# A 12-stage decoder: four inner layers as straight code with late stages in another order, causal attention scores as pairs of 64-row products

### Which function is being tuned?

```python
def _L1_xattn_ref(...):                       # the four inner layers, H = 16, hd = 8
    for l in range(4):
        h = rmsnorm(x, n1[l])
        qkv = h @ Wqkv[l].T + bqkv[l]
        q, k, v = jnp.split(qkv, 3, axis=-1)
        q = apply_rope(split_heads(q, H), cos, sin)
        k = apply_rope(split_heads(k, H), cos, sin)
        v = split_heads(v, H)
        o = merge_heads(sdpa(q, k, v, causal_bias)) @ Wo[l].T + bo[l]
        x = x + o
        h2 = rmsnorm(x, n2[l])
        qc = split_heads(h2 @ Wq_c[l].T, H)
        kc, vc = jnp.split(memory @ Wkv_c[l].T, 2, axis=-1)
        x = x + merge_heads(sdpa(qc, split_heads(kc, H), split_heads(vc, H), cross_bias)) @ Wo_c[l].T
        h3 = rmsnorm(x, n3[l])
        x = x + jax.nn.silu(h3 @ Wg[l].T) * (h3 @ Wu[l].T) @ Wd[l].T
    return rmsnorm(x, nf)

# L1_attn: q and k of 8 + 4 columns a head, scores clipped to +-80, causal, softmax
# L2_attn: q and k of 8 columns a head, causal, softmax
# L3_attn: scores times exp(-g * distance), no softmax
x = x + _L1_attn_ref(_layernorm(x), ...)
x = x + _L1_xattn_ref(_layernorm(x), ctx_1024, itok_BxS_0_255, ...)
x = x + _L1_ffn_ref(_layernorm(x), ...)
x = x + _L2_attn_ref(_layernorm(x), ...)
```

### What does the change do?

Each half of the rows (64) now holds two of the four heads, so the keys (in two attentions the queries) need two masked copies and not four, and a unit's scores are two products over 64 rows, one on each half. The causal mask is added by two products of 256 columns and not one of 512. A unit with one key block takes a pair of banks like the others, so every unit waits for the exponentials two units before it. The first attention (12 columns a head) has no masked copies any more and four 64-row products. The stacking copies outside the inner layers alternate between ScalarE and VectorE and read PSUM directly. The inner layers are straight code, with two sets of semaphores in turn and no barrier at the end of a layer; in a layer's late part turn_out2, project2, the last context output, turn_next and two VectorE steps have other places. The same edits are made in the function `attend`.

```diff
-    c["mask8"] = np.stack([(p % 32) // 8 == j for j in range(4)], 1)
+    c["mask8"] = np.stack([(p % 16) // 8 == j for j in range(2)], 1)
...
+            half = g // 2
+            sel = np.zeros((rows, ROWG, P), np.float32)
             for i in range(ROWG):
                 for part in parts:
                     for r in range(g):
-                        sel[g * i + r, i, g * part + r] = 1.0
+                        sel[g * i + r, i, 64 * (r // half) + half * part + r % half] = 1.0
...
-    def last_of_body(self):
-        yield
-        self.nc.all_engine_barrier()
...
-            by_act = 1 if heads > 2 else 0
-            def copy_of_last(g):
-                return dst[:, g, heads - 1, :].bitcast(F32)
+            def places(k):
+                n, t, i, c = units[k]
+                g, dst = t * ROWG + i, jobs[n][1]
+                return [(dst[:, g, j, cols(c)], masks[:, j:j + 1]) for j in range(2)] if n == 0 and copies == 2 else [(dst[:, g, cols(c)], None)]
...
-                    for k, (n, t, i, c) in enumerate(units):
-                        g = t * ROWG + i
+                    for k in range(0, len(units), 2):
                         act.wait_ge(s_product, k + 1)
-                        act.activation(jobs[n][1][:, g, cols(c)], self.bank(k % 8)[0:m, :], ACT.Copy).then_inc(s_copied, 1)
-                        if by_act and k >= NCH and k % NCH == 0 and k <= G * NCH:
-                            g = k // NCH - 1
-                            act.wait_ge(s_copied, k)
-                            act.activation(dst[:, g, 0, :], copy_of_last(g), ACT.Copy, scale=masks[:, 0:1]).then_inc(s_masked["act"], 1)
+                        for dst, mask in places(k):
+                            ins = act.activation(dst, self.bank(k % 8), ACT.Copy, scale=1.0 if mask is None else mask)
+                        ins.then_inc(s_taken["act"], 1)
...
-                    for g in range(G):
-                        dve.wait_ge(s_copied, (g + 1) * NCH)
-                        for j in range(by_act, heads - 1):
-                            dve.tensor_scalar(dst[:, g, j, :], copy_of_last(g), masks[:, j:j + 1], None, ALU.mult).then_inc(s_masked["dve"], 1)
-                        if g >= 2:
-                            last_head(g - 2)
-                    last_head(G - 2)
-                    last_head(G - 1)
+                    for k in range(1, len(units), 2):
+                        dve.wait_ge(s_product, k + 1)
+                        for dst, mask in places(k):
+                            ins = dve.tensor_copy(dst, self.bank(k % 8)) if mask is None else dve.tensor_scalar(dst, self.bank(k % 8), mask, None, ALU.mult)
+                        ins.then_inc(s_taken["dve"], 1)
...
+    def head_pairs(self, pe, out, queries, keys):
+        for a in range(2):
+            rows = slice(64 * a, 64 * a + 64)
+            pe.matmul(out[:, 2 * a:2 * a + 2, :, :].rearrange("p j k c -> p j (k c)"), queries[rows, :], keys[rows, :, :], start=True, stop=False)
...
-                        if HS == 4:
-                            for q in range(HALVES):
-                                if n >= 2:
-                                    pe.wait_ge(s_clip, 2 * (n - 2) + q + 1)
-                                pe.matmul(sbank(n)[:, q * CH:(q + 1) * CH], Ks[:, i, ks],
-                                          Qx[:, i, :, b * S + q * P:b * S + (q + 1) * P], start=True, stop=True).then_inc(s_scores, 1)
...
+                        q0 = first(kb) * P
+                        out_of = lambda a: sbank(n)[:, a * CH:(a + 1) * CH].rearrange("p (j s) -> p j s", j=2)[:, :, q0:S]
+                        rows = lambda a: slice(64 * a, 64 * a + 64)
+                        for a in range(2):
+                            if n >= 2:
+                                pe.wait_ge(s_clip, 2 * (n - 2) + a + 1)
+                            if pairs:
+                                pe.matmul(out_of(a), Ks[rows(a), i, ks], Qx[rows(a), i, :, b * S + q0:(b + 1) * S], start=True, stop=True).then_inc(s_scores, 1)
+                            else:
+                                pe.matmul(out_of(a)[:, 0, :], Ks[rows(a), 2 * i, ks], Qx[rows(a), 2 * i, b * S + q0:(b + 1) * S], start=True, stop=True)
+                        if not pairs:
+                            for a in range(2):
+                                pe.matmul(out_of(a)[:, 1, :], Ks[rows(a), 2 * i + 1, ks], Qx[rows(a), 2 * i + 1, b * S + q0:(b + 1) * S],
                                           start=True, stop=True).then_inc(s_scores, 1)
...
-                with nc.Fori(0, LAYERS) as layer, self.last_of_body():
-                    wff.source = of_layer("inner_ffn", layer)
-                    w.source = of_layer("inner_attn", layer + 1)
-                    self.inner_layer(y, w, wff, wm, allow, V)
+                for layer in range(LAYERS):
+                    wff.source = self.dram["inner_ffn"][layer, :, :]
+                    w.source = self.dram["inner_attn"][layer + 1, :, :]
+                    self.inner_layer(layer, y, w, wff, wm, allow, V)
...
-                 ("query", 1, 0, "act"), *turned(2), *turned(3), *turned(4), *turned(5), ("turn_out2", 0, 0, "act"),
-                 *turned(6), ("project2", 0, 0, "dve"), *turned(7), ("turn_norm2", 0, 0, "act"), ("turn_out2", 1, 0, "act"),
+                 ("query", 1, 0, "act"), *turned(2), *turned(3), *turned(4), ("turn_out2", 0, 0, "act"), *turned(5),
+                 ("project2", 0, 0, "dve"), *turned(6), *turned(7), ("turn_norm2", 0, 0, "act"), ("turn_out2", 1, 0, "act"),
                  ("project2", 1, 0, "dve"), ("turn_norm2", 1, 0, "act"), ("turn_next", 0, 0, "act")]
...
-                self.sb("rstd", [P, 3, NT]) as rstd, Phase(nc, Phase.LONG) as ph:
+                self.sb("rstd", [P, 3, NT]) as rstd, Phase(nc, Phase.LONG + Phase.LONG_EACH * (layer % 2)) as ph:
...
-            heads4 = lambda n: self.bank(sbanks[n].start, len(sbanks[n]))[:, 0:len(sbanks[n]) * CH].rearrange("p (k j c) -> p j k c", j=4, c=P)
+            heads4 = lambda n: self.bank(2 * (n % 2), 2).rearrange("p (j k c) -> p j k c", j=4, c=P)[:, :, 0:units[n][1] + 1, :]
...
-                        if n < 4:
-                            pe.wait_ge(s_copied, 9 + n)
+                        if n < 2:
+                            pe.wait_ge(s_copied, 10 + 2 * n)
                         if i == 0 and q == 0 and b % 2 == 0:
                             pe.wait_ge(s_copied, 6 * (b // 2 + 1))
                             pe.wait_ge(s_late_heads, 2 * (b // 2 + 1))
-                        if before[n] is not None:
-                            pe.wait_ge(s_exp, 4 * (before[n] + 1))
-                        qs = Qs[:, i, b * S + q * P:b * S + (q + 1) * P]
-                        for kb in range(q + 1):
-                            o = self.bank(sbanks[n].start + kb)
-                            diag = kb == q
-                            last = pe.matmul(o, qs, Kx[:, i, :, b * S + kb * P:b * S + (kb + 1) * P], start=True, stop=not diag)
-                            if diag:
-                                last = pe.matmul(o, self.identb[:, :], self.causalb[:, :].unsqueeze(1).to_broadcast([P, 4, P]),
-                                                 start=False, stop=True)
+                        if n >= 2:
+                            pe.wait_ge(s_exp, 4 * (n - 1))
+                        self.head_pairs(pe, heads4(n), Qs[:, i, b * S + q * P:b * S + (q + 1) * P], Kx[:, i, :, b * S:b * S + (q + 1) * P])
+                        for a in range(2):
+                            last = pe.matmul(heads4(n)[:, 2 * a:2 * a + 2, q, :], self.identb[:, :],
+                                             self.causalb[:, :].unsqueeze(1).to_broadcast([P, 2, P]), start=False, stop=True)
                         last.then_inc(s_scores, 1)
...
                     context_scores(7)
+                    on_the_way("turn_out2", 0)
                     context_turn(5)
-                    on_the_way("turn_out2", 0)
+                    on_the_way("project2", 0)
                     context_out(2)
                     context_turn(6)
                     context_back(2)
-                    on_the_way("project2", 0)
                     context_turn(7)
                     on_the_way("turn_norm2", 0)
+                    context_out(3)
                     up(0, 0)
-                    context_out(3)
                     up(0, 1)
                     context_back(3)
                     up(0, 2)
@@ -2041,9 +2004,9 @@
                     on_the_way("turn_norm2", 1)
                     up(1, 0)
                     up(1, 1)
-                    on_the_way("turn_next", 0)
                     up(1, 2)
                     up(1, 3)
+                    on_the_way("turn_next", 0)
                     down(1)
...
-                                    for j in range(4):
+                                    for j in range(2):
...
                     context_ot(1)
```

(72 more changed lines are left out.)

82 lines of the change are left out of this document (29 added, 53 removed).

### What does the profiler show before the change?

The page is one execution under the profiler, slowest core; times in us unless marked ns, Lnnn a source line. Parts: engine busy times, 40 slices in busy tenths (PEclk is TensorE's granted clock), DMA queues, the critical chain, the costliest instruction groups (busy, mean ns, idle before and its releaser), DMA issues. The chain is left out here.

```text
span 1768.5 us, 26322 instructions
## 1 busy us (share of the span) xinstructions
PE 1342.1 (76%) x9517; PEld 886.7 (50%) x9517; DVE 1101.3 (62%) x2206; ACT 774.3 (44%) x1682; POOL 319.4 (18%) x299
## 2 busy tenths in 40 slices
PE   6755787488878987798779884967978566977775
PEld 4422444255445654465446542954644364536665
DVE  4677485588638773887477756237858426857332
ACT  2233264176526653665357540326737136123132
POOL 1111025220002000300030002620020340012154
PEclk8888787699989999999989996988989687988878
DMA  2000000100010000000000003840000360010065
GB/s 114 10 14 1 13 1 1 56 1 1 1 37 1 1 1 19 19 1 1 19 19 1 1 19 102 294 140 1 1 12 1 97 189 2 2 49 1 27 217 197
DMA packets 30022, 74.33 MB, mean 42 GB/s; under 512 B 4656, under 2 KB 16048, under 8 KB 29520
## 3 DMA queue, kind: packets, MB, share of 16 engines
q1 hardware_dynamic: 26000, 64.69, 10.7%
q0 software_dynamic: 3904, 8.00, 1.9%
HBM read 65.54 MB, written 7.14 MB: 41 GB/s over the span
## 5 line engine op out<-in xcount | busy, mean ns | idle before, releaser
L2143 ACT ACTIVATE region<-ps,nmax 128x256 f32<-128x256 f32 (+1 forms) x512 | 172.9, 433 | 37.3 <-DVE nmax L2349 35.9
L2349 DVE TENSOR_REDUCE nmax<-ps 128x4 f32<-128x512 f32 (+1 forms) x128 | 121.9, 955 | 48.1 <-PE ps L1815 47.4
L2193 POOL TENSOR_TENSOR rstd<-var,constants 128x4 f32<-128x4 f32 x24 | 24.2, 1009 | 599.6 <-DVE var L2260 599.6
L2308 DVE COPY turned_probs<-ps 128x512 f32<-128x512 f32 x160 | 106.4, 681 | 5.5 <-PE ps L1827 5.5
L1827 PE MATMUL ps<-constants,region 128*128 128x128 f32 x768 | 108.9, 276 | 0.3 <-ACT region L2143 0.2
L457 POOL TENSOR_TENSOR rstd<-var,constants 128x4 f32<-128x4 f32 x30 | 31.9, 1064 | 401.4 <-DVE var L437 328.7
L2532 PE MATMUL ps<-sortedT,expert 128*128 128x128 f32 x672 | 93.9, 292 | 11.0 <-issue 7.1
L1827 PEld LDWEIGHTS ps<-constants,region 128*128 128x128 f32 x768 | 91.8, 142 | 14.3 <-DVE turned_probs L2308 2.1
L2532 PEld LDWEIGHTS ps<-sortedT,expert 128*128 128x128 f32 x672 | 86.5, 205 | 15.2 <-issue 8.4
L1813 PE MATMUL ps<-Kx,Qs 128*128 128x512 f32 x192 | 81.2, 480 | 7.2 <-ACT Qs L2067 5.4
L464 PE MATMUL ps<-identb 128*128 128x512 bf16 x77 | 28.6, 535 | 69.2 <-PEq L2455 24.4
(11 more groups left out here) (411 smaller groups left out, 3237.1 us busy)
## 6 DMA issues: line engine op xcount, KB each, us to landing
expert<-in_L_experts SPq DMA_DIRECT2D x38, 578.0 KB, 5.4
expert<-in_L_experts SPq DMA_DIRECT2D x23, 768.0 KB, 6.1
w_attn<-in_inner_attn SPq DMA_DIRECT2D x10, 385.5 KB, 3.6
normal_rows<-nrm SPq DMA_DIRECT2D x5, 512.0 KB, 3.3
w_L_xattn<-in_L_xattn SPq DMA_DIRECT2D x2, 1056.0 KB, 6.2
gathered<-output_rows SPq DMA_DIRECT2D x4, 512.0 KB, 4.3
selections<-in_selections SPq DMA_DIRECT2D x1, 1856.0 KB, 10.2
w_ffn<-in_inner_ffn SPq DMA_DIRECT2D x4, 384.5 KB, 4.0
```

The lines of the kernel that those rows point to most:

```text
L2143: act.activation(pr[:, n % 3, 0:q + 1, j, :], heads4(n)[:, j, :, :], ACT.Exp, bias=nmax[:, n % 4, j:j + 1]).then_inc(s_exp, 1)
L2308: dve.tensor_copy(pT[:, slot_of["probs", n, kb], :, :], self.bank(4 + m % 2)).then_inc(s_taken4["dve"], 1)
L2349: dve.tensor_reduce(nmax[:, n % 4, :], heads4(n), AX.XY, ALU.max, negate=True).then_inc(s_max, 1)
```

### How fast was the old version?

| | before |
|---|---|
| median of 3 runs | 1776.11 us (1769.34 to 1779.09) |
| profiled execution, its own time | 1770.37 us |
| its span | 1768.5 us |
| granted TensorE clock, mean | 0.876 |
| TensorE matmul busy | 1342.1 us (76%) |
| VectorE busy | 1101.3 us (62%) |
| ScalarE busy | 774.3 us (44%) |
| GpSimd busy | 319.4 us (18%) |
| instructions | 26322 |

### Faster or slower?

Faster: a run takes 4.8% less time than it did.

| | before | after |
|---|---|---|
| median | 1772.72 us (1768.65 to 1779.09) | 1688.11 us (1682.12 to 1693.91) |
| span of the profiled execution | 1768.5 us | 1682.6 us |
| ratio | | 0.9516, 95% interval 0.949 to 0.9541 |

What follows compares the result with a forecast made beforehand. The prediction took inner causal attention as bound by TensorE, then by VectorE after the change. It summed 24 + 16 + 10 + 4 + 13 + 14 = 81 us, or 1695, held back 5, and predicted 1700 us, range 1668 to 1732.

Steps and rivals of the forecast that it cites:

- the attention loops of the inner layers: Causal attention of the inner layers: overlapping 64-row score products save 10 us a layer; VectorE then limits, so 6 counted, 24 in all.
- the other attentions: Three attentions outside the inner layers: 13 us from sharing stacking copies with VectorE, 6 + 6 + 2 = 14 us from loops.
- the late order: Late part of each inner layer: the new order gives perhaps 1 us a layer, 4 in all.
- straight code: Start of an inner layer: TensorE idles 6.07 us; unrolling takes 3.5 of it back three times, 10 us.
- the clock and the shorter lookahead: Whole kernel: 5 us held back for clock lost in thinner stretches and for one-block units looking two units ahead, not four.
- Stacking: Inner layers, 13.7 us a layer: half the masked copies go, the 32 selection products stay; 4 us a layer, 16 in all.
- The stacking term: Outside the inner layers: stacking copies, all on ScalarE, are shared with VectorE; 13 us over three attentions.
- The loop term: Loops of the three attentions outside the inner layers: 6 + 6 + 2 = 14 us from halved score products, the last bound by VectorE.

### Why was the prediction right in its total and wrong in its terms?

The kernel went from 1772.7 to 1688.1 us. The forecast of 1700 us held by luck: its errors cancelled. Of 24 us expected from the attention loops of the inner layers 0.3 came, of 27 us from the other attentions 12.0, and 7.6 us were lost in the first scores (from a layer's first mask product to its first turned probabilities), for which there was no term. Against that the late order, put at 4 us, brought 44, and straight code, put at 10, shows 19.6.

**The main cause is the late order**, the new places of the late steps of an inner layer: output projection and context output earlier on TensorE, the last hidden product of the first tokens on VectorE ahead of the second tokens' projection. With it alone the kernel took 1735.7 us, ratio 0.9763 (0.9734 to 0.9792), about 42 us of the 85. The prediction gave it "perhaps 1 us a layer" without looking at that stretch's waits. They stood in the trace. TensorE in order of time, kernel before, end of the second inner layer:

```profile
671.17 0.83 PE L1863 MATMUL ps<-constants,nrm 128*128 128x128 f32 x4 [2.49 <-DVE nrm L2265]
672.77 3.37 PE L1977 MATMUL ps<-xT,w_ffn 128*128 128x512 f32 x4 [0.78 <-ACT xT L2088]
...
677.07 1.98 PE L1977 MATMUL ps<-xT,w_ffn 128*128 128x512 f32 x4
...
687.29 2.94 PE L1987 MATMUL ps<-w_ffn,after_keys 128*128 128x128 f32 x24 [3.03 <-DVE after_keys L2338]
```

and the kernel after, where the same work has other lines:

```profile
637.49 0.82 PE L1826 MATMUL ps<-constants,nrm 128*128 128x128 f32 x4 [0.44 <-DVE nrm L2228]
638.24 1.07 PE L1889 MATMUL ps<-after_keys,V 128*32 128x256 f32 x16
639.24 3.70 PE L1940 MATMUL ps<-xT,w_ffn 128*128 128x512 f32 x8
...
648.04 2.16 PE L1950 MATMUL ps<-w_ffn,after_keys 128*128 128x128 f32 x17
```

Three things go. The wait for the norm falls from 2.49 to 0.44 us, because the output projection is issued while context turns are still left to fill TensorE. The wait ahead of the down products, 3.03 us for a VectorE product that stood behind a projection and its statistics, goes. And the first up products, which open the feed-forward part, run at the higher of the clock's two levels: four of them took 3.37 us, now eight take 3.70. Rows of engine time around the first up products, kernel before, then after:

```profile
core 0: us, PE busy (x) PEld busy (x) DVE busy (x) ACT busy (x) POOL busy (x), PEclk, DMA share, GB/s
668.00:673.00 5.00, 1.71 (x9) 1.20 (x10) 3.10 (x9) 1.85 (x4) 1.01 (x1) 0.92 0.01 3
673.00:677.00 4.00, 4.00 (x20) 1.36 (x20) 0.69 (x1) 1.62 (x2) 0.00 (x0) 0.68 0.00 0
```

```profile
633.00:639.00 6.00, 5.56 (x61) 3.89 (x60) 4.06 (x11) 4.67 (x8) 1.01 (x1) 1.00 0.01 1
639.00:643.00 4.00, 4.00 (x19) 1.79 (x11) 0.69 (x1) 3.11 (x5) 0.00 (x0) 1.00 0.00 0
```

(1.00 is 2.4 GHz, 0.50 is 1.2.) The clock stood at 0.68 behind five microseconds with 1.71 us of TensorE work, and at 1.00 behind six with 5.56. With the output projection put back to its old place and all else as after, the kernel took 1709.5 us: that place alone is worth 21 us. In that run the wait is back, but the low clock (0.66) falls on the small products now ahead of the up products, of which eight took 3.76 us at 1.00. What is left of the late gain, 5.6 us a layer in the feed-forward stretch (130.0 us over the four layers before, 107.6 in that run), stayed. By the traces of the second layer it is the 3.03 us wait, which the VectorE product moved ahead of the projection removes, 1.4 us of clock in the first four up products (3.37 us, the next four 1.98), and 1.1 us of a context output product that only moved to the other side of the cut. None of these was run by itself.

**The attention loops of the inner layers: 24 us forecast, 0.3 measured.** The loop, from the first to the last turned probabilities of a layer's causal attention, took 72.4 to 72.5 us a layer before and 71.0 to 72.9 after. Two steps failed, and the clock took part of what was left. First the price: the prediction took 0.42 us for a full-row product from busy time over count, and 0.20 us for a 64-row one. Both hold the tail of the pipeline. TensorE in order of time, one unit with two key blocks, before and after:

```profile
596.17 0.73 PE L1813 MATMUL ps<-Kx,Qs 128*128 128x512 f32 x2
596.75 0.39 PE L1815 MATMUL ps<-causalb,identb 128*128 128x512 bf16 x1
596.98 0.60 PE L1827 MATMUL ps<-constants,region 128*128 128x128 f32 x4
```

```profile
567.87 0.50 PE L676 MATMUL ps<-Kx,Qs 64*128 64x512 f32 x2
568.30 0.39 PE L1778 MATMUL ps<-causalb,identb 128*128 128x256 bf16 x2
568.53 0.60 PE L1790 MATMUL ps<-constants,region 128*128 128x128 f32 x4
```

The 64-row products do overlap: two take 0.50 us, two full-row ones 0.73. But a lone product takes 0.50 as well, so the second full-row product had cost only 0.23. From the scores to the turning of the probabilities it is 0.81 us before and 0.66 after, 0.15 us less; for a unit with one block 0.57 and 0.55. That is 16 x 0.15 + 16 x 0.02 = 2.7 us a layer, not the 10 that the prediction priced (it counted 6 of them). The Trainium skill, in "Trainium Kernel Development and Optimization", Performance Expectations, says that matmul busy time is a bad measure of how close a kernel is to roofline, because matmuls are pipelined; the trace agrees on the pipelining, with 0.73 us for two beside 0.50 for one.

Second the limit: the prediction read 32.8 busy of 34.3 us as a TensorE bound. With the score products issued twice in the kernel after, a loop grew by 2.5 us in the mean; with half of the longer maxima's columns left out, 8.5 us of VectorE work a loop, it shrank by 3.6. So no engine holds it. TensorE's scores, VectorE's maximum and ScalarE's exponential hand each unit on in turn, and of work added or taken at one of them less than half shows (2.5 of 5.6 us, 3.6 of 8.5).

Third the clock. In the first layer, at granted clock 1.00 in both kernels, the loop did fall, from 72.4 to 71.0 us: 1.3 of the 2.7 us. In the other three it starts at a lower clock (0.70, 0.77 and 0.69 in its first 8 us, where the kernel before has 1.00, 0.90 and 0.89) and gains nothing. The first 8 us of the loop, in the kernel before for the second layer, then in the kernel after for the first and the second:

```profile
559.60:567.60 8.00, 7.51 (x59) 4.61 (x59) 6.86 (x10) 6.98 (x23) 0.00 (x0) 1.00 0.01 2
```

```profile
369.40:377.40 8.00, 7.33 (x76) 4.65 (x74) 7.30 (x10) 5.86 (x19) 0.00 (x0) 1.00 0.01 2
530.40:538.40 8.00, 7.46 (x55) 4.45 (x53) 5.96 (x8) 4.07 (x14) 0.00 (x0) 0.70 0.00 1
```

The three layers with the low start are those with a table load ahead of the loop (next paragraph), where the first scores take 4.0 us and not 2.9. That the longer stretch lowers the clock was not run by itself. The prediction named the clock and the shorter lookahead, and held back 5 us for both together.

**Stacking: 16 us forecast, 17.0 measured; price and limit right.** The stretch fell from 13.8 to 14.0 us a layer to 9.6. But 7.6 us came back in the first scores, which the prediction had no term for. 2.8 of them are there when the inner layers are straight code and nothing else is changed. ScalarE in order of time, second layer, in the kernel before and in that kernel:

```profile
526.28 1.28 ACT L2052 ACT_TABLE_LOAD   x1 [7.15 <-PEq L291]
```

```profile
547.08 2.22 ACT L2065 ACTIVATE Qs<-ps 128x512 fp32r<-128x512 f32 x4
549.32 1.28 ACT L2141 ACT_TABLE_LOAD   x1
550.61 1.66 ACT L2141 ACTIVATE region<-ps,nmax 128x128 f32<-128x128 f32 x6
```

The 1.28 us table load for the exponential now stands between the last copy and the first exponential; in the loop it was done at the body's entry, while ScalarE was idle. In layers two to four the stretch took 1.6 to 2.0 us before and 2.8 in straight code alone; the first layer has no such load and stayed at 1.8. "ScalarE activation tables: per-element evaluation and per-set limits" of the Trainium skill, Table sets in the compiler and the runtime, says that the back end places table loads per block; the load at the entry of the loop body, 1.28 us at 526.28, agrees with it. The other part is the third unit, which now has to wait for the first unit's exponentials. TensorE in the kernel after, second layer:

```profile
529.44 0.58 PE L676 MATMUL ps<-Kx,Qs 64*128 64x256 f32 x2 [1.75 <-ACT region L2106]
```

There the stretch takes 4.0 us in layers two to four; with straight code and the late order but the old score banks it took 2.5 to 2.8.

**Unrolling: 10 us forecast, 19.6 seen at the same stretches, of which a little over half was kept when it was made alone.** The idle time fell by 13.4 us over three boundaries, 4.5 each and not 3.5. The prediction missed that the products behind the idle time had run at a granted clock of 0.60; at 1.00 eight of them take 3.67 and not 6.47 us. The start of the second layer, before, then after:

```profile
530.00:537.00 7.00, 6.96 (x14) 3.36 (x15) 3.89 (x7) 0.00 (x0) 1.26 (x1) 0.60 0.02 6
```

```profile
505.00:512.00 7.00, 6.09 (x22) 3.43 (x23) 6.60 (x12) 1.21 (x2) 2.99 (x3) 1.00 0.32 112
```

With straight code alone the kernel took 1763.9 us, ratio 0.9933 (0.9906 to 0.996), 12 us: the feed-forward stretch of the old order became 2.5 us longer in layers two to four, at a clock of 0.52 and not 0.68 in layer two, and the table load stood in the way.

**The other attentions: 27 us forecast, 12.0 seen outside the inner layers.** That this is more than scatter, eight traces show: outside the inner layers the four kernels with the old operands (four masked copies, full-row score products) take 1043.6 to 1053.8 us and the four with the new ones 1036.6 to 1041.4, 11 us less in the mean. By the times all that the new operands are worth, inner layers and the rest, is 24 us: with straight code and the late order but the old operands the kernel took 1717.5 us. The stacking term (13 us) came in part. From the first stacking product to the first score product the three attentions took 18.7, 14.3 and 16.3 us before and 18.0, 11.1 and 12.3 after, 7.9 us less. The loop term (14 us) failed as in the inner layers: from the first to the last score product 56.2, 62.8 and 46.4 us became 55.4, 62.2 and 46.2, 1.6 us less. In the first attention's stacking ScalarE was busy all of 17.0 us and then 11.78 of 16.7, but TensorE was busy 16.93 and then 16.67, so taking work off ScalarE freed next to nothing; and its loop ran at 0.71 of the clock before and 0.65 after. Stacking and loop of that attention, before, then after:

```profile
234.00:251.00 17.00, 16.93 (x64) 11.51 (x64) 15.00 (x24) 17.00 (x36) 1.60 (x1) 0.86 0.01 1
253.00:311.00 58.00, 47.60 (x448) 28.20 (x447) 33.74 (x70) 29.66 (x36) 33.39 (x32) 0.71 0.00 1
```

```profile
233.60:250.30 16.70, 16.67 (x64) 13.46 (x64) 14.20 (x22) 11.78 (x22) 1.56 (x1) 0.86 0.00 1
252.00:311.00 59.00, 47.05 (x534) 30.53 (x531) 34.11 (x70) 29.88 (x37) 34.32 (x32) 0.65 0.01 1
```

### What carries over to other kernels?

Price a product by the distance between starts in a dense stretch, never by busy time over count, and call an engine the limit of a loop only when one more pass on it lengthens the loop by as much. Where a diff moves steps about, read the waits of just that stretch first: a wait of 2 to 3 us costs itself and, where wide products stand right behind it, can cost their clock too. Gains that hang on the clock need not add up: straight code alone made the feed-forward stretch 7.3 us longer, and with the late order beside it that loss was gone.

### What did the runs show of the hardware?

- Two float32r products on the two 64-row halves, 512 columns each, end 0.50 us after the first starts, as one full-row product does; full-row products of 512 columns follow each other in 0.23 us at full clock.
- With 4.5 us of idle time taken out of a layer's start by straight code alone, the granted clock of the products behind it went from 0.60 to 1.00, and 140 us later in the same layer that of the first up products was 0.52 and not 0.68. In the first layer, which no boundary precedes, that stretch is at 0.50 in both kernels. Why the later stretch fell was not found.
- Behind first scores of 4.0 us with TensorE busy for 2.0 of them, the granted clock of the next 8 us was 0.70 (second layer, kernel after); behind first scores of 1.6 us it was 1.00 (kernel before).
- The same table load of 1.28 us is free at the entry of this loop body, where ScalarE was idle for 7.15 us, and comes with first scores about 0.9 us longer a layer in straight code (1.6 to 2.0, then 2.8 us).
